# A graph attention kernel: the last chunk of every group by row fetches of two engines, without a loop

## What was changed

SyncE and ScalarE fetch the rows of chunk 31 of every group from group 2 on, 80 rows by SyncE and 48 by ScalarE, straight into G; the tile own and its copy are gone, and the list of offsets has an entry for every group. The two-step loop becomes 56 steps written out. The sums on TensorE and VectorE begin two chunks later in each step.

```diff
-                nc.vector.tensor_scalar(spans[:, :], ix[:, 2 * CG - 1:COLS:2 * CG], (4 * D).bit_length() - 1, None, ALU.logical_shift_left)
+                nc.vector.tensor_scalar(spans[:, :], ix[:, CG - 1:COLS:CG], (4 * D).bit_length() - 1, None, ALU.logical_shift_left)
...
-                def steps(eng, step, links=None, n=0):
-                    step(0, 0, 0, True, False)
-                    step(1, 1, 0, True, True)
-                    step(2, 0, 1, True, True)
-                    before = links.n if links else 0
-                    with eng.Fori(1, PAIRS) as i:
-                        if links:
-                            links.base = (i - 1) * n
-                        step(2 * i + 1, 1, i, True, True)
-                        step(2 * i + 2, 0, i + 1, True, True)
-                        if links:
-                            assert links.n == before + n, links.n - before
-                    if links:
-                        links.n, links.base = before + (PAIRS - 1) * n, 0
-                    step(NGRP, 1, PAIRS, False, True)
+                def steps(eng, step):
+                    for g in range(NGRP + 1):
+                        step(g, g % 2, g // 2, g < NGRP, g > 0)
...
-                PART = [(0, 24), (24, 72), (72, 96), (96, L)]
+                LISTS = [hop * (USES[0] - 1), hop * USES[1]]
+                flat = tab[hop].rearrange("n d -> (n d)").bitcast(u8)
+
+                def row_loads(eng, offsets, p, r0, r1, landed):
+                    for r in range(r0, r1, 16):
+                        regs = [eng.alloc_register(f"tail{next(serial)}") for _ in range(16)]
+                        eng.reg_load(regs, offsets[0:1, p, r:r + 16])
+                        for j, reg in enumerate(regs):
+                            at = eng.snap(reg, donate=True, min_val=0, max_val=4 * D * N)
+                            eng.dma_start(G[r + j:r + j + 1, p, CG - 1, L:L + D].bitcast(u8), flat[bass.ds(at, 4 * D)].rearrange("(a d) -> a d", a=1)).then_inc(landed, 16)
 
                 @block.sync
                 def _(sp):
-                    def fetch_list(k):
-                        sp.dma_start(tails[:, :], tails_d[bass.ds(k * L, L)].rearrange("(a l) -> a l", a=1)).then_inc(own_list, 16)
-
-                    def fetch(k, r0, r1):
-                        for r in range(r0, r1, 8):
-                            regs = [sp.alloc_register(f"tail{next(serial)}") for _ in range(8)]
-                            sp.reg_load(regs, tails[0:1, r:r + 8])
-                            for j, reg in enumerate(regs):
-                                at = sp.snap(reg, donate=True, min_val=0, max_val=4 * D * N)
-                                sp.dma_start(own[r + j:r + j + 1, :].bitcast(u8), flat[bass.ds(at, 4 * D)].rearrange("(a d) -> a d", a=1)).then_inc(own_in[hop], 16)
-                    flat = tab[hop].rearrange("n d -> (n d)").bitcast(u8)
-                    fetch_list(1)
+                    def fetch_list(g, p):
+                        sp.dma_start(tails[0:1, p, :], tails_d[bass.ds(g * L, L)].rearrange("(a l) -> a l", a=1)).then_inc(sp_list[p], 16)
+                    fetch_list(2, 0)
...
-                        if p == 0 and reached(g, 2):
-                            sp.wait_ge(own_list, 16 * (hop * PAIRS + k))
+                        if reached(g, 2):
+                            sp.wait_ge(sp_list[p], 16 * (LISTS[p] + k))
                             sp.sem_inc(sp_turns, 1)
-                            if hop or reached(g, 3):
-                                sp.wait_ge(own_ok, hop * (PAIRS - 1) + k - 1)
+                            sp.wait_ge(sc_ok, C0 + CG * (g - 1))
                             sp.sem_inc(sp_turns, 1)
-                        if reached(g, 2):
-                            fetch(k, *PART[2 * p])
+                            row_loads(sp, tails, p, 0, 32, sp_rows[hop][p])
...
-                            fetch(k, *PART[2 * p + 1])
-                            if p:
-                                fetch_list(k + 1)
+                            row_loads(sp, tails, p, 32, SPR, sp_rows[hop][p])
+                            fetch_list(g + 1, 1 - p)
...
-                            if not reached(g, 2) and CG * g + u < EARLY[hop] or p and u == CG - 1 and reached(g, 2):
+                            if not reached(g, 2) and CG * g + u < EARLY[hop] or u == CG - 1 and reached(g, 2):
...
-                            for v in ((2 * (u - 12), 2 * (u - 12) + 1) if 12 <= u < 28 else ()):
+                            for v in ((2 * (u - 14), 2 * (u - 14) + 1) if 14 <= u < 30 else ()):
...
+                    def fetch_list(g, p):
+                        act.dma_start(tailsA[0:1, p, SPR:L], tails_d[bass.ds(g * L + SPR, L - SPR)].rearrange("(a l) -> a l", a=1)).then_inc(act_list[p], 16)
+                    fetch_list(2, 0)
+
                     def step(g, p, k, logits, sums):
                         if not sums:
                             return
                         pq, q = 1 - p, g - 1
+                        if logits and reached(g, 2):
+                            act.wait_ge(act_list[p], 16 * (LISTS[p] + k))
+                            act.sem_inc(act_turns, 1)
+                            act.wait_ge(sc_ok, C0 + CG * (g - 1))
+                            act.sem_inc(act_turns, 1)
+                            row_loads(act, tailsA, p, SPR, L, act_rows[hop][p])
+                            fetch_list(g + 1, 1 - p)
...
-                        if logits and p and reached(g, 2):
-                            act.wait_ge(own_in[hop], 16 * L * k)
-                            nc.scalar.copy(G[:, p, CG - 1, L:L + D], own[:, :]).then_inc(own_ok, 1)
...
-                                    if p and j == 3:
-                                        dve.wait_ge(gath[p][j], hop * (128 + 112 * (PAIRS - 1)) + 128 + 112 * k)
-                                        if reached(g, 2):
-                                            dve.wait_ge(own_ok, hop * (PAIRS - 1) + k)
+                                    if j == 3:
+                                        dve.wait_ge(gath[p][j], hop * (128 + 112 * (USES[p] - 1)) + 128 + 112 * k)
                                     else:
                                         dve.wait_ge(gath[p][j], 128 * (hop * USES[p] + k + 1))
                                 if u % 2 == 0:
                                     dve.wait_ge(x_ok, X0 + CG * g + u + 2)
+                                if u == CG - 1 and reached(g, 2):
+                                    dve.wait_ge(sp_rows[hop][p], 16 * SPR * k)
+                                    dve.wait_ge(act_rows[hop][p], 16 * (L - SPR) * k)
...
-                            for v in ((2 * (u - 14), 2 * (u - 14) + 1) if 14 <= u < 30 else ()):
+                            for v in ((2 * (u - 16), 2 * (u - 16) + 1) if u >= 16 else ()):
```

More of the change, by code:

```diff
@@ L45, in gnn_kernel @@
     links_d = nc.dram_tensor("links", [NGRP + 1, 2, CG], f32, kind="Internal").ap()
-    tails_d = nc.dram_tensor("tails_d", [(COLS // (2 * CG)) * L], i32, kind="Internal").ap()
+    tails_d = nc.dram_tensor("tails_d", [(COLS // CG) * L], i32, kind="Internal").ap()
     first_ix = nc.dram_tensor("first_ix", [NGRP + 1, CG], i32, kind="Internal").ap()
@@ L60, in reached @@
         def reached(step, k):
-            return not isinstance(step, int) or step >= k
+            return step >= k
         class Count:
@@ L147, in gnn_kernel @@
             firstb = sb(s0, "firstb", [L, CHUNKS])
-            spans = sb(s0, "spans", [L, COLS // (2 * CG)], i32)
+            spans = sb(s0, "spans", [L, COLS // CG], i32)
             eT = sb(s0, "eT", [D, 4 * L])
@@ L651, in gnn_kernel @@
         hop_n = sem("hop_n")
-        sp_turns = sem("sp_turns")
-        own_in = [sem(f"own_in{k}") for k in range(HOPS)]
-        own_list, own_ok = sem("own_list"), sem("own_ok")
+        sp_turns, act_turns = sem("sp_turns"), sem("act_turns")
+        sp_rows, act_rows = ([[sem(f"{n}{k}{p}") for p in range(2)] for k in range(HOPS)] for n in ("sp_rows", "act_rows"))
+        sp_list, act_list = ([sem(f"{n}{p}") for p in range(2)] for n in ("sp_list", "act_list"))
         pe_turns, dve_turns, pool_turns = sem("pe_turns"), sem("dve_turns"), sem("pool_turns")
@@ L660, in gnn_kernel @@
         assert NGRP % 2
+        SPR = 80
         NG = 7
@@ L668, in __init__ @@
             def __init__(self, eng, start):
-                self.eng, self.n, self.base = eng, start, 0
+                self.eng, self.n = eng, start
             def __call__(self, ins):
@@ L673, in __call__ @@
                 self.n += 1
-                self.eng.wait_ge(hop_n, self.base + self.n)
+                self.eng.wait_ge(hop_n, self.n)
         for hop in range(HOPS):
@@ L688, in gnn_kernel @@
                 fd = sb(s2, f"fd{hop}", [1, 2, CG], i32)
-                own = sb(s2, f"own{hop}", [L, D])
-                tails = sb(s2, f"tails{hop}", [1, L], i32)
```

(20 more changed lines are left out.)

## What the kernel has to compute

```python
def _hop(emb, head, tail, rel_e, W, N):
    a_input = jnp.concatenate([emb[head], emb[tail]], axis=-1)
    e = jnp.sum(a_input @ W * rel_e, axis=-1)
    e = jax.nn.leaky_relu(e, 0.2)
    seg_max = jax.ops.segment_max(e, head, num_segments=N)
    ex = jnp.exp(e - seg_max[head])
    denom = jax.ops.segment_sum(ex, head, num_segments=N)
    alpha = ex / denom[head]
    agg = jax.ops.segment_sum(emb[tail] * alpha[:, None], head, num_segments=N)
    return agg + emb

rel_e = relation_emb[edge_type]        # 212500 edges, 64 relations
res = emb = x                          # 12500 x 64, f32
for _ in range(2):
    emb = _hop(emb, src, dst, rel_e, W, N)
    emb = emb / jnp.maximum(jnp.linalg.norm(emb, axis=-1, keepdims=True), 1e-12)
    res = 0.5 * res + emb
return layernorm(x + res)
```

## The kernel as it stood

| | |
|---|---|
| median of 3 runs | 5345.05 us (5342.5 to 5363.19) |
| profiled execution | 5348.6 us, span 5346.9 us |
| PE busy | 2987.4 us (56%) |
| DVE busy | 4005.8 us (75%) |
| ACT busy | 1366.3 us (26%) |
| POOL busy | 3363.1 us (63%) |
| DMA queues, share of 16 engines | software 11.2%, hardware 10.4% |

### Its profile

The page is one execution under the profiler, slowest core; times in us unless marked ns, Lnnn a source line. Parts: engine busy times, 40 slices in busy tenths (PEclk is TensorE's granted clock), DMA queues, the critical chain, the costliest instruction groups (busy, mean ns, idle before and its releaser), DMA issues. The chain is left out here.

```text
span 5346.9 us, 117484 instructions
## 1 busy us (share of the span) xinstructions
PE 2987.4 (56%) x23525; PEld 2355.1 (44%) x23525; DVE 4005.8 (75%) x14104; ACT 1366.3 (26%) x5170; POOL 3363.1 (63%) x3581
## 2 busy tenths in 40 slices
PE   2333215566566666666566766666666666666663
PEld 0211104455454455545455454444545544445542
DVE  8999987777777777677677677777777777777776
ACT  3444322121121221221212431221212212212125
POOL 0000027777777777777777277777777777777774
PEclk9555557777777777776777677777777777777776
DMA  3000022222222222222222522222222222222224
GB/s 68 0 0 0 0 37 68 57 52 57 56 54 58 53 54 56 56 52 55 56 56 52 105 68 56 53 56 57 52 60 52 56 57 56 53 56 56 57 52 76
DMA packets 276678, 277.63 MB, mean 52 GB/s; under 512 B 183291, under 2 KB 191761, under 8 KB 276170
## 3 DMA queue, kind: packets, MB, share of 16 engines
q0 software_dynamic: 110976, 113.86, 11.2%
q1 hardware_dynamic: 165194, 159.36, 10.4%
HBM read 256.84 MB, written 16.10 MB: 51 GB/s over the span
## 5 line engine op out<-in xcount | busy, mean ns | idle before, releaser
L809 POOL DMA_INDIRECT G<-rows,ixs x3408 | 3243.3, 952 | 1053.4 <-issue 1002.2
L986 DVE SCALAR_TENSOR_TENSOR acc<-acc,aS,psY 65x128 f32 x3520 | 1206.5, 343 | 825.6 <-PE psY L873 576.2
L824 PE MATMUL psX<-PT,oht 128*128 x3532 | 938.2, 266 | 1283.6 <-DVE logit L945 1138.8
L873 PE MATMUL psY<-G,wr 128*65 128x128 f32 x7040 | 1296.3, 316 | 173.5 <-DVE acc L986 154.0
L945 DVE CUSTOM_DVE_ANT_0 junk<-psX,G 128x192 f32<-128x192 f32 x3520 | 1158.3, 346 | 102.2 <-DMA G<-rows,ixs 52.5
L824 PEld LDWEIGHTS psX<-PT,oht 128*128 128x128 bf16 x3532 | 407.7, 115 | 1565.2 <-issue 1550.0
L873 PEld LDWEIGHTS psY<-G,wr 128*65 128x65 f32 x7040 | 905.3, 164 | 262.8 <-issue 227.6
L827 PE MATMUL psX<-v2lo,oht 128*128 128x128 bf16 x3532 | 947.6, 268 | 0.0
L826 PE MATMUL psX<-v,oht 128*128 128x128 bf16 x3532 | 945.7, 268 | 0.0
L825 PE MATMUL psX<-PTlo,oht 128*128 x3532 | 926.1, 262 | 0.2
L901 ACT ACTIVATE wr<-G,wS 128x64 f32<-128x64 f32 x3520 | 862.9, 333 | 0.0
(11 more groups left out here) (182 smaller groups left out, 2429.6 us busy)
## 6 DMA issues: line engine op xcount, KB each, us to landing
tb<-types_lin SPq DMA_DIRECT2D x222, 512.0 KB
own<-rows SPq DMA_DIRECT2D x6800, 0.2 KB
G<-rows,ixs POOLq DMA_INDIRECT x3468
G<-rows SPq DMA_DIRECT2D x28, 224.0 KB, 4.8
res<-rows SPq DMA_DIRECT2D x28, 224.0 KB, 4.8
mt<-marks_d SPq DMA_DIRECT2D x110, 48.1 KB
rows<-G SPq DMA_DIRECT2D x2, 1568.0 KB, 12.7
rows<-G SPq DMA_DIRECT2D x14, 224.0 KB, 3.7
```

Source lines behind the costliest of these rows:

```text
L809: nc.gpsimd.indirect_dma_start(G[:, p, u, L:L + D], None, tab[hop], bass.IndirectOffsetOnAxis(ap=ixs[:, p, u:u + 1], axis=0)).then_inc(gat ...
L824: nc.tensor.matmul(x[:, 0:L], piece, PT[:, bass.ds(first, L)], start=True, stop=False)
L873: nc.tensor.matmul(psY[:, v % 8, :], wr[:, v // 16, v % 16, :], G[:, pq, v, 0:L], start=True, stop=True).then_inc(y_ok, 1)
L986: nc.vector.scalar_tensor_tensor(spot, spot, aS[:, pq, v:v + 1], psY[:, v % 8, :], ALU.mult, ALU.add).then_inc(acc_ok, 1)
```

## Timing with the edit

Change in run time: -1.4%.

The changed kernel takes 5273.19 us (median of 4, 5266.85 to 5281.1) against 5347.48 us (4 runs) for the kernel before; the ratio is 0.9857, with a 95% interval of 0.9838 to 0.9877. That is 74 us less. The two profiled executions, whose spans are 5346.9 and 5274.8 us, show 72 us.

What follows compares the result with a forecast made beforehand. The prediction took GpSimd's issue of indirect gathers to pace the kernel inside the hops. From 5345 us it took 68 us for 54 gathers and added 3 us for the offsets list: 5280 us, range 5264 to 5335.

Steps and rivals of the forecast that it cites:

- The main cause: GpSimd in both hops: 54 fewer indirect gathers at 1.256 us each, all on the path, 68 us less.
- The loop's turns: VectorE's 11 pauses, 32.3 us in 800 us: removing them gives about 2.9 us a pair of reserve, no time.
- The row fetches: SyncE's transfers in each group: 37.8 us in all, claimed to fit tightly in GpSimd's 38.9 us.
- two terms of their sum: SyncE's turn: 80 rows at 0.42 us, 33.8 us, and seven other transfers at about 0.57 us each.
- The feared case: SyncE beside ScalarE: rows slow to 0.464 us, SyncE paces at 41.1 us a group, about 5505 us; slower given 0.13.
- ScalarE's rows: ScalarE before its first exponential: 48 rows, about 20 us, fit into a wait of 27 us a group.
- The later sums: Sums two chunks later in each step: only move work that VectorE has room for.
- The small terms: Before the first hop: a longer list of offsets may cost a few us, entered as 3 us.

## Looking back

### Why the prediction was right, and where a step was off

**The main cause.** GpSimd's chain of indirect gathers sets the time of both hops, and the change takes 54 gathers out of it. The prediction said 54 x 1.256 = 68 us, all on the path, and 5280 us; the kernel takes 5273.19 us. The trace shows 3354 gathers for 3408 and a chain that is 78.0 us shorter, of which 54 x 1.258 = 67.9 us are the gathers. With these gathers given back to GpSimd, their rows no longer fetched by SyncE and ScalarE and all else of the change kept, the kernel took 5335.31 us, 0.9974 of the time before in place of 0.9857: about 63 us of the 74 us came back.

**The loop's turns are reserve.** The prediction said that VectorE's pauses at the loop's turn, 32.3 us in 800 us, would give no time, because VectorE waits for GpSimd. With the steps written out and nothing else changed the ratio was 0.9986 (0.9970 to 1.0001), and VectorE's waits for gathers went from 10.7 to 74.2 us in the same stretch. The Trainium skill, "Runtime: NRT & Kernel Launch", section "Instruction fetch mechanics", says that a taken branch whose target isn't in the window already fetched stalls the engine, and that kernels prefer full unrolling for that. The trace agrees as far as a pause of about 2.9 us a turn on VectorE, which only the looped code has; what VectorE waits for in it isn't in the trace. The run shows that the pauses were worth at most 0.3% here.

**The row fetches fit, but two terms of their sum were mis-sized.** This was the step with the narrowest room: 33.8 us for 80 rows and 4.0 us for seven other transfers, 37.8 us of SyncE's work in a turn of 38.9 us. SyncE had more room than that: a row took 0.378 us in place of 0.42, and SyncE still waited 42.0 us of 800 for the sums, 2.0 us a group. The rest of a turn was larger than the prediction had it: of 38.4 us, 30.2 us were rows and 2.0 us the wait for the sums, so that 6.2 us and not 4.0 went to all else. The two errors pull against each other, 36.4 us for 37.8, and that the sum erred to the safe side was in part luck. The rate of before was read where SyncE loads 8 offsets at a time into registers and writes the tile own; the changed code loads 16 and writes G. With the steps written out and 8 kept, 48 rows still took 20.23 us, so the loop wasn't the reason; the larger load is the likely one, and no run changed it alone. The feared case, a row that slows by a tenth when two engines issue at once and a kernel of 5505 us, didn't come: SyncE took 0.378 us a row beside ScalarE and 0.389 us a row with all 128 rows to itself. What it costs when a queue doesn't fit shows in that last kernel: SyncE's turn became 55.7 us and the time 7066.5 us.

The Trainium skill, "Perfetto Trace Analysis", section "DMA Optimizations", says that where the generation of descriptors is the bottleneck, balancing DMAs over SyncE, ScalarE and GpSimd may help. The traces agree: GpSimd's chain lost 78.0 us, and SyncE's needed ScalarE's help to stay under it.

**ScalarE's rows lie in idle time.** The prediction put about 20 us into a wait of 27 us. The 48 rows took 18.5 us and ended 7 us before the exponential began.

**The later sums do nothing for the time.** The prediction said only that VectorE had room for them. With the sums at their old place the ratio was 0.9858 against 0.9857; VectorE waited 87.9 us of 800 for products in place of 19.1 us, and 60.8 for gathers in place of 118.6.

**The small terms missed, and partly cancelled.** The prediction added 3 us for the longer list of offsets; its store took 1.918 us on SyncE's queue, as before (1.915 us), and GpSimd's chain began 1.3 us later. It didn't see that the mean gather would get 3 ns shorter, 10 us over the kernel. Given back are these 1.3 us, 1.9 us between the two hops and 2.7 us from the last gather to the end (123.3 in place of 120.6 us). So 78.0 - 1.3 - 1.9 - 2.7 = 72.1 us, the difference between the two spans. The kernel with the 54 gathers given back stays 0.26% under the one before; what part of that the written-out steps have, the later sums or the missing copy out of own stays open: neither of the first two moved the time alone beyond its interval, and the copy wasn't tried alone.

### What to carry to other kernels

An engine whose only idle time is its own issue time, with gaps that never exceed it, is the pace, and an operation taken from it is worth its start-to-start time, not its busy time: 1.25 us here for 0.95 us busy. Before moving work to another queue, add up that queue's whole turn and hold it against the new, shorter period, since the queue that takes the work may become the next pace: 36 us fitted in 38.8 us, 55.7 us cost a third of the run time. Pauses of an engine that waits elsewhere for the pacing one are reserve, and removing them turns them into that wait.

### What the runs showed of the hardware that was not expected

Gathers are not all equal. Most take 0.94 or 0.95 us on GpSimd, but of the 3408 in the groups of the kernel before 204 took 0.98 to 1.2 us, and of the 3354 in the kernel after 71. Of 95 long ones between 1000 and 2800 us of the kernel before, 76 overlap VectorE's bf16 comparison that makes a one-hot piece (128 x 1024 elements, 0.52 us); of all 1432 gathers there 207 do. Timeline of the kernel before, 3900 to 3902 us:

```profile
3900.56 0.94 POOL L809 DMA_INDIRECT G<-rows,ixs  x1 [0.31 <-issue]
3901.70 0.48 DVE L913 TENSOR_SCALAR oht<-tb,tcol 128x1024 bf16<-128x1024 bf16 x1
3901.81 1.20 POOL L809 DMA_INDIRECT G<-rows,ixs  x1 [0.30 <-issue]
```

Where a gather overlaps the comparison, it is long in the main when the comparison starts up to 0.3 us before the gather or about 0.4 us into it: in the kernel before 170 of 204 such overlaps are long, and 5 of the other 290. So the number of long ones depends on how the two engines lie to each other. Most of the remaining long ones overlap a scan of VectorE, above all those that find the running maxima (32 x 128 elements, 0.41 us): over the profiles of the kernels before and after, of the steps alone written out, of the gathers given back and of the sums at their old place there are 654 long gathers, 463 overlap a comparison, 174 more a scan, and 17 neither. The overlap is shown and that it is the cause isn't, as no run changed one of these operations.

The number was 152 with the steps alone written out, 147 with the sums at the old place and 71 or 80 in the two profiles with the late sums. Above a usual gather's 0.945 us the long ones cost 26.7 us in the kernel before, 20.2 with the old sums and 7.3 us in the kernel after. The kernel after gives a part of that back, since its other gathers take 946 ns in the mean, for 944 before. The Trainium skill, "DMA: Bandwidth & Descriptors", section "SWDGE vs HWDGE vs iDMA", says that VectorE in some of its modes locks GpSimd out of the memory in which GpSimd writes its descriptors, and that DMAs issued by SyncE and ScalarE don't pass there. The 76 of 95 agree with the first half, and that 131 of the 207 overlaps lengthened nothing bounds it; no run here tests the second.

The written-out code also has a single pause of GpSimd near its first gathers of the second hop: 24.4 us in the profile with the steps alone written out and 24.7 us in that with the old sums, but 4.2 and 3.9 us in the other two written-out profiles, and 9.3 us in the loop. There is another near the first gathers of the first hop: 5.3 us in the loop, 3.9 with the steps alone written out, 14.2 with the old sums, 10.4 with the gathers given back and 11.0 us in the kernel after. What sets them wasn't found. Together they are as large as the spread of these kernels' times (5336.57 to 5357.67 us with the steps alone written out): with the old sums they are 38.8 us and in the kernel after 15.2 us, 23.6 us less, and the two profiled spans, 5298.3 and 5274.8 us, differ by 23.5 us.
